# An LSTM with attention behind it: gate inputs injected once per 16 steps in fp32, instead of once per step in bf16 parts

### What is the reference?

```
x_proj = einsum('ntd,df->ntf', x, Wx) + b          # gate inputs, known ahead
def step((h, c), xp_t):
    h_bar = xp_t + h @ Wh                           # 2 x 256 by 256 x 1024
    i, f, o = sigmoid(h_bar[:, 0:256]), sigmoid(h_bar[:, 256:512]), sigmoid(h_bar[:, 512:768])
    g = tanh(h_bar[:, 768:1024])
    c = f * c + i * g
    h = o * tanh(c)
x = x + hs
q, k, v = split(x @ c_attn_w + c_attn_b)            # 16 heads; one image key and value in front
out = softmax(mask(q @ k.T / sqrt(16))) @ v
x = x + out @ c_proj_w + c_proj_b
```

### What was edited?

The gate inputs are stored in fp32 and come back 64 steps (128 rows) at a time. Once per body an fp32 product puts the gate inputs of all 16 steps into 32 rows of each column group; each step then multiplies with all the h of the body so far as the stationary tile, 2 columns in the first step and 32 in the last, so that its own rows come out right and rows that were used before are added to without being read again. The cell state moves on by two columns per step with it. The split on GpSimd, its bf16 parts, and the staging tiles of keys, values, weights, biases and x are gone; operands are read where they lie, and the rounded keys of all tiles stay in SBUF. Wx, its bias and the image weights take the space of keys and values that come later. Before the first step, the first chunk of gate inputs goes straight to its tile, and Wh is loaded last.

```
-xp_dram = nc.dram_tensor("gate_inputs", (SEQ * BATCH // ROWS, PARTS, ROWS, GATES * D), BF16, kind="Internal").ap()
+xp_dram = nc.dram_tensor("gate_inputs", (CHUNKS, P, GATES * D), F32, kind="Internal").ap()
...
-            def group(b, lhsT, rhs, start, stop, lo=0, hi=HALF):
+            def group(b, st, lhsT, rhs, start, stop, lo=0, hi=HALF, rows=P):
+                first_row = rows % P
                 for j in range(QUADS):
                     at = j * D + b * HALF
-                    last = mm(gp[b][LANES * j:LANES * j + BATCH, lo:hi], lhsT, rhs[:, at + lo:at + hi],
-                              start=start, stop=stop, skip_group_check=True, tile_position=(0, LANES * j))
+                    last = mm(gp[b][LANES * j:LANES * j + BATCH * (st + 1), lo:hi], lhsT, rhs[:, at + lo:at + hi],
+                              start=start, stop=stop, skip_group_check=True, tile_position=(first_row, LANES * j))
...
-            def inject(step):
-                half, k = divmod(step, STEPS // 2)
+            def inject(g):
+                chunk, i = divmod(g, CHUNK_GROUPS)
+                rows = slice(ROWS * i, ROWS * (i + 1))
                 for b in range(KT):
-                    group(b, pick[:, BATCH * k:BATCH * k + BATCH], xp_st[half], True, False)
+                    group(b, STEPS - 1, pick[rows, :], xp_st[chunk % 2][rows, :], True, False, rows=ROWS * i)
...
-                        h = [ring[:, (st - 1) % STEPS, k, :] for k in range(KT)]
+                        h = [ring[:, n % 2, k, 0:st + 1, :].rearrange("p t b -> p (t b)") for k in range(KT)]
...
-                    if lstm:
-                        nxt = (st + 1) % STEPS
-                        if nxt == 0:
-                            pe.wait_ge(xp_in[0], 16 * (BODIES * ph + n + 2))
-                        if nxt == STEPS // 2:
-                            pe.wait_ge(xp_in[1], 16 * (BODIES * ph + n + 1))
+                    if lstm and st == STEPS - 1 and BODIES * ph + n + 1 < BODIES * PHASES:
+                        chunk, group_in_chunk = divmod(BODIES * ph + n + 1, CHUNK_GROUPS)
+                        if chunk and not group_in_chunk:
+                            pe.wait_ge(xp_in[chunk % 2], 16 * ((chunk + 1) // 2))
                         for b in range(KT):
                             pe.wait_ge(t_done[b], t + st + 1)
-                        inject(nxt)
+                        inject(BODIES * ph + n + 1)
...
-                    last = mm(o, kst[:, kb * BLOCK:(kb + 1) * BLOCK], q_head[:, j, :], start=True,
+                    last = mm(o, kv_all[:, tile, kb * BLOCK:(kb + 1) * BLOCK], q_head[:, j, :], start=True,
...
-        k_r = sb("k_rounded", [P, SEQ], F32R)
+        k_r = sb("k_rounded", [P, BODIES, SEQ], F32R)
```

More of the change, by code:

```diff
@@ L43 @@
 TILES = HEADS // QUADS
-ROWS = STEPS // 2 * BATCH
-PARTS = 3
+ROWS = STEPS * BATCH
 CHUNK = 4
@@ L50 @@
 CHUNKS = SEQ // XCH
+CHUNK_GROUPS = XCH // STEPS
 MASK_ROW, MAX_ROW = HDIM, HDIM + 1
@@ L99, in lstm_attention @@
         headc = sb("headc", [P, QUADS])
[L101 to L105, removed]
+        xp_st = [sb(f"xp_st{i}", [P, GATES * D]) for i in range(2)]
+        pick = sb("pick_rows", [P, ROWS])
         Tsb = [sb(f"gates_t{b}", [P, IFG]) for b in range(KT)]
@@ L123, in lstm_attention @@
         VIMG = sb("VIMG", [QUADS, BODIES, P])
[L124 to L133, removed]
+        Wx = kv_all[:, 4, :].rearrange("p (k c) -> p k c", k=KT)
+        bx = kv_all[:, 5, 0:GATES * D]
+        Buk = kv_all[0:1, 5, SEQ:SEQ + TILES * P].rearrange("o (t m) -> o t m", t=TILES)
+        Buv = kv_all[0:1, 5, SEQ + TILES * P:SEQ + 2 * TILES * P].rearrange("o (t m) -> o t m", t=TILES)
+        Wuk = kv_all[:, 6, 0:SEQ].rearrange("p (k t m) -> p k t m", k=KT, t=TILES)
+        Wuv = kv_all[:, 7, 0:SEQ].rearrange("p (k t m) -> p k t m", k=KT, t=TILES)
         qT = sb("qT", [P, BLOCK])
         q_r = sb("q_rounded", [P, BLOCK], F32R)
-        k_r = sb("k_rounded", [P, SEQ], F32R)
+        k_r = sb("k_rounded", [P, BODIES, SEQ], F32R)
         q_head = sb("q_head", [P, QUADS, BLOCK])
@@ L141, in lstm_attention @@
         PT = sb("PT", [P, QUADS, PHASES, BLOCK])
-        xps = PT[:, 0, :, :].rearrange("p k q -> p (k q)")
+        xps = [PT[:, i, :, :].rearrange("p k q -> p (k q)") for i in range(CHUNK)]
         PTi = sb("PTi", [QUADS, BLOCK])
@@ L201, in wait, with stores @@
                 eng.wait_ge(semaphore, count)
+        def stores(chunk):
+            return (chunk + CHUNK - 1) // CHUNK
         def misc_use(ph, n, new, old, name):
@@ L258, in _ @@
             for dst, source in FIRST:
-                sp.dma_start(dst, source).then_inc(loaded_first, 16)
+                sp.dma_start(dst, source).then_inc(loaded_x, 16)
+            for dst, source in RECURRENT:
+                sp.dma_start(dst, source).then_inc(loaded_h, 16)
             sp.wait_ge(ones_set, 1)
@@ L262, in _ @@
                 sp.dma_start(dst, source).then_inc(loaded, 16)
[L264 to L286, removed]
@@ L287, in _, with store_gate_inputs, stage_gate_inputs @@
-            sp.wait_ge(loaded, 16 * len(REST))
-            sp.dma_start(wst[:], Wqk[:, 0]).then_inc(wst_in, 16)
+            def store_gate_inputs(chunk):
+                sp.wait_ge(xp_add, PIECES * (chunk + 1))
+                sp.dma_start(xp_dram[chunk], xps[chunk % CHUNK]).then_inc(xp_out[chunk % CHUNK], 16)
+            def stage_gate_inputs(chunk):
+                sp.wait_ge(xp_out[chunk % CHUNK], 16 * stores(chunk))
+                sp.dma_start(xp_st[chunk % 2][:, :], xp_dram[chunk]).then_inc(xp_in[chunk % 2], 16)
@@ L290, in body @@
             def body(ph, n, lstm, new, old):
                 t = BLOCK * ph + STEPS * n
-                T = tiles_before(ph, n)
-                cur, B = (ph - 1) % 2, ph
-                if lstm:
[L296 to L300, removed]
@@ L328, in body @@
-                if lstm:
[L330 to L347, removed]
+                if ph == 0:
+                    for chunk in (2 * n + 1, 2 * n + 2):
+                        if chunk < CHUNKS:
+                            store_gate_inputs(chunk)
+                    if n == 0:
+                        stage_gate_inputs(1)
@@ L348, in body @@
+                if lstm:
+                    chunk, group = divmod(BODIES * ph + n, CHUNK_GROUPS)
+                    if group == CHUNK_GROUPS - 1 and chunk + 2 < CHUNKS:
+                        sp.wait_ge(g_ready[1], t + 1)
+                        stage_gate_inputs(chunk + 2)
                 if old and not inner(n):
@@ L380, in _ @@
-            last_bodies(last_body)
             sp.wait_ge(misc_free, last_use(BODIES - 1, "end") + 1)
             for b in range(BATCH):
-                sp.dma_start(out[b, SEQ - BLOCK:, :], OUT[(PHASES - 1) % 2][:, b, :]).then_inc(out_stored, 16)
-            sp.wait_ge(out_stored, 16 * BATCH * PHASES)
-            sp.wait_ge(wst_in, 16 * (BODIES * PHASES + 1))
-            sp.wait_ge(xp_out, 16 * PARTS * (CHUNKS + 1))
-            for u in range(2):
-                sp.wait_ge(x_in[u], 16 * (BODIES + 1))
+                sp.dma_start(out[b, SEQ - BLOCK:, :], OUT[(PHASES - 1) % 2][:, b, :]).then_inc(out_stored[(PHASES - 1) % 2], 16)
@@ L391, in _ @@
+            for i in range(2):
+                sp.wait_ge(out_stored[i], 16 * BATCH * PHASES // 2)
         @block.gpsimd
         def _(pool):
-            nc.gpsimd.memset(zero[:, :], 0.0)
             nc.gpsimd.memset(ones_mask[:], 1.0).then_inc(ones_set, 1)
-            pool.wait_ge(ones_set, 1)
-            def split(piece, pieces, chunks):
-                cols = slice(piece * PIECE, (piece + 1) * PIECE)
-                x, parts = xps[:, cols], [xp_parts[:, i, cols] for i in range(PARTS)]
-                pool.wait_ge(xp_add, pieces)
-                wait(pool, xp_out, 16 * PARTS * chunks)
-                done = 4 * (pieces - 1)
-                zeros = zero[:, :].to_broadcast([P, PIECE])
-                tt = nc.gpsimd.tensor_tensor
-                tt(parts[0], x, zeros, ALU.add).then_inc(xp_split, 1)
-                pool.wait_ge(xp_split, done + 1)
-                tt(x, x, parts[0], ALU.subtract).then_inc(xp_split, 1)
-                pool.wait_ge(xp_split, done + 2)
-                tt(parts[1], x, zeros, ALU.add).then_inc(xp_split, 1)
-                pool.wait_ge(xp_split, done + 3)
-                tt(parts[2], x, parts[1], ALU.subtract).then_inc(xp_split, 1)
@@ L416, in _ @@
-            for c in range(PIECES):
-                split(c, c + 1, 0)
-            pool.wait_ge(loaded, 16 * len(REST))
-            nc.gpsimd.tensor_copy(bst[:], Bqk[:, 0]).then_inc(bst_ready, 1)
-            def body(ph, n, lstm, new, old):
-                if ph == 0:
-                    for i in range(2 * PIECES):
-                        split(i % PIECES, PIECES * (2 * n + 1) + i + 1, 2 * n + 1 + i // PIECES)
-                if not new:
-                    return
-                first = ph == 1 and not inner(n)
-                if first:
```

(105 more changed lines are left out.)

199 lines of the change are left out of this document (53 added, 146 removed).

### What does the profiler show before the change?

One profiled execution on the slowest core, in us unless ns is written; L12 is line 12 of the kernel. 1 busy time (PEld: TensorE's weight loads), 2 busy tenths in 40 slices (PEclk: granted clock), 3 DMA queues, 4 the chain that ended last, 5 costly groups with the idle time before them and its releaser, 6 DMA issues.

```text
span 2601.5 us, 138937 instructions
## 1 busy us (share of the span) xinstructions
PE 2367.6 (91%) x57464; PEld 1700.0 (65%) x57464; DVE 1941.0 (75%) x15710; ACT 1109.4 (43%) x4931; POOL 289.2 (11%) x527
## 2 busy tenths in 40 slices
PE   4878889999999999999999999999999999999898
PEld 2444466666666666666676666766776777777666
DVE  4777767777777777777777778887788778777443
ACT  1333334444444444444444444444544454454232
POOL 3455430000000000000000000000000000000110
PEclk8999989999999999999999999999999999998899
DMA  4211110000100010110111111111111111111111
GB/s 154 62 51 50 53 53 21 26 24 24 34 30 26 29 33 28 34 34 31 37 36 33 38 40 37 34 42 38 44 39 44 39 47 40 45 46 35 61 70 59
DMA packets 79209, 110.99 MB, mean 43 GB/s; under 512 B 8718, under 2 KB 45966, under 8 KB 78195
## 3 DMA queue, kind: packets, MB, share of 16 engines
q1 hardware_dynamic: 78580, 102.11, 11.7%
HBM read 21.07 MB, written 15.47 MB: 14 GB/s over the span
## 4 chain that ended last, share of the span: by engine, by line
PE 67%; DVE 27%; issue 4%; ACT 2%; DMA 1%; POOL 0%; SPq 0%; DVEq 0%; POOLq 0%
PE gates_ps L485 35%; PE scores_ps L526 12%; DVE products L1046 6%; DVE gates_t L1059 4%; DVE state L1056 4%; DVE gates_t L1062 4%; PE scores_ps L514 2%; DVE q_head L1137 2%; PE misc_ps L643 2%; DVE mx L1035 2%; DVE h_ring L1068 2%; ACT tanh_oc L893 2%; PE misc_ps L644 1%; PE misc_ps L661 1%; PE misc_ps L704 1%
## 5 line engine op out<-in xcount | busy, mean ns | idle before, releaser
L485 PE MATMUL gates_ps<-Wh,h_ring 128*2 128x128 f32 (+1 forms) x40960 | 1112.9, 252 | 35.9 <-DVE h_ring L1068 31.4
L885 ACT ACTIVATE state<-gates_t 128x6 f32<-128x6 f32 x2048 | 436.0, 213 | 1132.4 <-DVE gates_t L1059 1018.9
L485 PEld LDWEIGHTS gates_ps<-Wh,h_ring 128*2 128x2 f32 x40960 | 772.7, 84 | 164.4 <-DVE h_ring L1068 68.0
L1046 DVE CUSTOM_DVE_ANT_1 products<-state 128x4 f32<-128x4 f32 x4096 | 548.2, 171 | 3.2
L1059 DVE STREAM_TRANSPOSE gates_t<-gates_ps 128x96 f32<-128x96 f32 x1024 | 288.4, 282 | 342.5 <-PE gates_ps L485 326.0
L893 ACT ACTIVATE tanh_oc<-state 128x4 f32<-128x4 f32 x2048 | 421.2, 206 | 174.6 <-DVE state L1046 57.5
L1068 DVE SCALAR_TENSOR_TENSOR h_ring<-tanh_oc 128x2 f32<-128x2 f32 x2048 | 364.4, 178 | 164.6 <-ACT tanh_oc L893 146.1
L485 PE MATMUL gates_ps<-xp_st,pick_rows 128*2 128x128 bf16 x8200 | 294.7, 218 | 139.5 <-DVE state L1056 108.4
L1056 DVE STREAM_TRANSPOSE state<-gates_ps 128x32 f32<-128x32 f32 x2048 | 392.9, 192 | 0.0
L526 PE MATMUL scores_ps<-q_head,kst 128*128 128x128 f32 x2304 | 356.0, 291 | 19.6 <-DVE q_head L1137 18.2
L526 PEld LDWEIGHTS scores_ps<-q_head,kst 128*128 128x128 f32 x2304 | 290.0, 192 | 97.3 <-issue 58.6
(11 more groups left out here) (143 smaller groups left out, 1892.8 us busy)
## 6 DMA issues: line engine op xcount, KB each, us to landing
wst<-Wqk SPq DMA_DIRECT2D x65, 256.0 KB, 2.4
gate_inputs<-xp_parts SPq DMA_DIRECT2D x51, 256.0 KB
xp_st<-gate_inputs SPq DMA_DIRECT2D x130, 96.0 KB, 2.0
x1st<-x SPq DMA_DIRECT2D x64, 128.0 KB, 2.2
kst<-kv_all SPq DMA_DIRECT2D x24, 256.0 KB, 2.3
vst<-kv_all SPq DMA_DIRECT2D x8, 512.0 KB, 2.9
kv_all<-kst SPq DMA_DIRECT2D x56, 64.0 KB, 1.8
vst<-kv_all SPq DMA_DIRECT2D x8, 448.0 KB, 3.1
```

The lines of the kernel that those rows point to most:

```text
L485: last = mm(gp[b][LANES * j:LANES * j + BATCH, lo:hi], lhsT, rhs[:, at + lo:at + hi], start=start, stop=stop, skip_group_check=True, tile_ ...
L885: nc.scalar.activation(gates[:, b, :, 0:O_AT].rearrange("p r g -> p g r"), Tsb[b][:, :].rearrange("p (g r) -> p g r", g=O_AT)[:, :, 0:BATC ...
L1046: last = v.tensor_tensor_reduce(out=products[b][:, r, :].rearrange("p (a k) -> p a k", a=2), in0=state[:, now, at:at + 8].rearrange("p (a ...
```

### How long did it take before?

| what | value |
|---|---|
| time, median of 3 runs | 2598.97 us (2596.06 to 2601.93) |
| the profiled execution: time, span | 2603.3 us, 2601.5 us |
| TensorE busy | 2367.6 us (91%) |
| VectorE busy | 1941.0 us (75%) |
| ScalarE busy | 1109.4 us (43%) |
| GpSimd busy | 289.2 us (11%) |
| GpSimd busy from 60 to 300 us, and from 1260 to 1580 us | 120.32 us, 14.54 us |
| TensorE busy from 1260 to 1580 us, and from 2420 us to the end | 303.92 us, 159.04 us |
| start of the last long group of gate products | 2408.08 us |
| mean granted TensorE clock | 0.986 |

### Faster or slower?

Run time went down by 3.6%.

| | before | with the change |
|---|---|---|
| time, median | 2600.45 us (4 runs, 2596.06 to 2604.23) | 2506.57 us (4 runs, 2502.35 to 2509.5) |
| ratio, 95% interval | | 0.9638 [0.9617, 0.966] |
| the profiled execution, span | 2601.5 us | 2507.5 us |

The kernel is 3.6% faster, 94 us. The forecast was 2,480 us, between 2,405 and 2,550.

A forecast was written before the change was run, and what follows sets the result against it. Each of 1,024 steps was taken as a chain through TensorE, VectorE and ScalarE, 2.10 us unless slowed by GpSimd or a full TensorE. 18 + 65 + 55 - 19 - 27 + 25 = 117 us saved: 2,480 us, between 2,405 and 2,550.

The forecast's parts named there:

- The start, 18 us saved: Before the first step: splitting, store and reload go, scaling Wh and one fp32 injection stay; about 18 us saved.
- Phase 0, 65 us saved: Phase 0, 128 steps: without GpSimd's split, steps alternating between 3.24 and 2.10 us all take about 2.10; 65 us saved.
- The injection off TensorE, 55 us saved: Other 896 steps: dropping 8 of 48 gate products gains about 0.12 us in perhaps half the steps, 55 us.
- The fp32 injection, 19 us lost: Between bodies: the fp32 injection costs back perhaps 0.3 us times 64, 19 us.
- Longer weight loads, 27 us lost: Every step: stationary tiles average 17 columns, not 2; two exposed loads at 13 ns cost 26 ns a step, 27 us.
- The way to slower, with every load exposed: All steps: no weight load hides, 40 loads cost 0.52 us per step, giving about 2,985 us; chance of slower 0.06.
- Staging out of bodies and tail, with GpSimd's smaller share of contention, 25 us saved: Bodies and tail: key and weight staging leave, and GpSimd contends less with VectorE; 25 us saved.

### Why the prediction came out as it did

The time lay in the forecast range, 27 us above its middle, and for the right kind of reasons, but with the weights between them wrong. The main cause of the gain is that GpSimd no longer works while VectorE runs the recurrence, and not that TensorE has fewer products. With GpSimd's four splitting operations alone put back, phase 0 grew from 275.3 to 341.5 us; with its key rounding and three small copies alone put back, phases 2 to 7 grew from 1722.4 to 1766.1 us. With the eight injection products per step alone put back, the kernel took 21 us more (2527.6 against 2506.6), and phase 0, where half of the 94 us were gained, did not grow (271.8 us). That the sum came so close is in part luck: the terms for the injection and for phase 0 were too large by some 34 and 18 us, the one for the weight loads by some 14 the other way.

In phases 2 to 7 the changed kernel is 35 us shorter, and 7 of these are not the change's work: in the profile of the kernel before, the clock fell to half for 17.1 us from 2339.4 us, and one body (16 steps) took 45.1 us where the others of phase 7 took 37.8 to 39.3. The change pays there for its fp32 injection (the first step of a body takes 2.46 to 2.90 us instead of 2.10 to 2.44, 19 us over 48 bodies) and for longer weight loads (9 us). So 56 us have to be explained. GpSimd's copies put back cost 44 us and the injections put back 21, which is 9 too many; the copies put back meet VectorE more often than they did before. By the steps that they met before, the copies cost 25 us, which with the injections is 46, or 10 too few. The account closes to within 10 us and no better.

Point by point:

- **The start, 18 us saved.** Right: the first h came 18.7 us earlier. No run took this stretch apart.
- **Phase 0, 65 us saved.** The mechanism was right: VectorE waits for GpSimd. The size was too large; 47 us were measured. The step that failed took "half of the steps at 3.24 us" from three rows of the chain. The phase's own length, 322.6 us for 127 steps or 2.54 on average, would have given (2.54 - 2.10) times 127, or 56, from which the dearer first steps take some 2.5, the longer loads 1.5 and the drop of the clock 4.
- **The injection off TensorE, 55 us saved.** The term was too large. It was right that the work lies in the wait for h in most steps, but half of the steps at 0.12 us each was a guess. Putting the products back made TensorE busy for 121 us more and cost 21 us (27 against a run in which the clock stood at half for equally long). A busy TensorE (91% before) did not mean that it set the step: in most steps a chain through VectorE and ScalarE did, 2.10 us before and 2.11 to 2.13 after.
- **The fp32 injection, 19 us lost.** Nearly right: 0.36 us per body and 0.46 in the last two phases, some 24 us.
- **Longer weight loads, 27 us lost.** Half: with two columns in every step the kernel was 12.5 us faster. The load's growth (13 ns) was right, but the step grew by 12 ns, as if one load per step were exposed, not two. The Trainium skill, TensorE: Matmul & The Clock Gate, "LDWEIGHTS (loading the stationary operand)", has a load grow with its columns at 1 ns per 1.2 columns, by which 15 more columns are an estimated 12.5 ns. The rows agree (97 against 84 ns). The way to slower, with every load exposed, did not come about.
- **Staging out of bodies and tail, with GpSimd's smaller share of contention, 25 us saved.** About right for the bodies, where GpSimd's copies cost 25 us by the steps that they met and 44 when put back, and too large for the tail, which gained nothing (190.0 us before, 191.2 after). GpSimd was busy for only 14.54 of 320 us in the bodies, but its share of time is not the cost: a copy of 0.39 us that meets the write of h holds up a whole step by 0.21.
- **Not foreseen: the clock, 6 to 10 us lost.** The changed kernel leaves out a last, useless round of gate-input products at the end of phase 0. The granted clock then stood at half for 41.0 us across the border of phases 0 and 1, instead of 13.7. With the products back the two bodies at the border took 9.6 us less, and the kernel 2500.4 us. This is why phase 1 alone became slower, by 6 us: with the products back it took 290.6 us, as before the change (290.5).

### What carries over to other kernels?

When a recurrence is set by a chain through a small engine, ask first what holds that engine up, in particular GpSimd operations on SBUF at the same time; the share of time for which GpSimd is busy says little, for what counts is which instruction of the chain it meets (86 us of the same copies cost about 25 us at one timing and 44 at another). Work taken off the engine that looks busiest turns into waiting if the chain runs elsewhere: compare the length of the steps in different phases with the chain's own length, and size a saving by the length of the whole phase and not by a few rows. Products that nobody needs may hold the clock up, so look at the granted clock where they are removed.

### What did the runs show of the hardware?

- A VectorE operation with two SBUF inputs that starts while a GpSimd operation on SBUF runs ends about 0.02 us after it, whatever its own size: 0.16 us of work took 0.63, 0.58, 0.97 and 0.37 us. This held for all 179 cell updates and writes of h that began more than 0.03 us into such an operation and over 0.16 us before its end with the split put back, and for all 104 with the copies put back; one that began within about 0.01 us of GpSimd's start was rarely held up (1 of 56 with the split put back). It happens with a GpSimd copy of two partitions as well. VectorE's transposes from PSUM did not change (0.28 us).
- Stationary tiles that grow from 2 to 32 columns in the same column group cost 12 ns per step of 40 products; the 40 products took 1.06 us at 2 columns, 1.08 at 20 and 1.09 at 32.
- A small stretch of lighter TensorE work costs beyond its own length: 8 steps without side products, and the clock stood at half for 41.0 us (23.9 and 30.7 in two other runs that lack the same products).
